# A dense attention stage whose Q and K are made transposed per pair of batches, rotated on the way out of PSUM, and scored in four 32-row groups

### Which function is being tuned?

```python
def _dense_branch(X, wqkv, wo):
    b, t, _ = X.shape                          # 8, 112, width 256
    qkv = jnp.einsum('bth,hnd->bntd', X, wqkv)  # 8 heads of 3 x 64
    Q, K, V = jnp.split(qkv, 3, axis=-1)
    pos = jnp.arange(t, dtype=X.dtype)
    Q = _rope(Q, pos, N_ROT, BASE)              # the first 32 of 64 features turn
    K = _rope(K, pos, N_ROT, BASE)
    att = jnp.einsum('bnqd,bnkd->bnqk', Q, K) / jnp.sqrt(jnp.asarray(HP, X.dtype))
    causal = jnp.tril(jnp.ones((t, t), bool))
    att = jnp.where(causal, att, -jnp.inf)
    AV = jnp.einsum('bnqk,bnkd->bnqd', jax.nn.softmax(att, axis=-1), V)
    return AV.transpose(0, 2, 1, 3).reshape(b, t, NH_D * HP) @ wo
```

### What was edited?

The weights of Q and K are copied once into a new order (`wqk1`), in the additive stage. With them one block of four matmuls of 224 columns gives Q or K of four heads for both batches of a pair, already transposed: 128 partitions are 4 heads x (16 rotating + 16 passing features), in two halves side by side. VectorE multiplies a block straight from PSUM by cosines and by sines (`turns`, which are made early from `angles` by two transposes and six scaled copies; the rows that don't rotate hold 1 and 0), and GpSimd adds the two products into `QR` or `KR`. The scores of a tile are eight matmuls with 32 contracted rows and 112 columns, in four groups of 32 rows, each group with a PSUM bank of its own. The loops are gone: each engine has one written-out order over the batches, in which tile b+1 is scored while b is finished. V is copied by ScalarE instead of VectorE, the output projection and the router scores have a bank of their own, layer norm is split in two and writes where its copies were put before, and the token pick is spread over the last three batches.

```diff
+        angles = sb("angles", [T, 2, 4, 32])
+        turns = sb("turns", [128, 2, 3, T])
...
+            act.wait_ge(weights_d_in, 16 * 5)
+            for c in range(DC):
+                for k in range(2):
+                    for r in range(2):
+                        src = wqkv1[:, c, k * NH * HP:(k + 1) * NH * HP].rearrange("p (m h x) -> p m h x", m=2, x=ROT)
+                        act.activation(wqk1[:, c, k, :, r, :].rearrange("p m (h x) -> p m h x", x=16),
+                                       src[:, :, :, r * 16:(r + 1) * 16], ACT.Copy)
...
-            layer_norm(dve, 0, 3 * PAIRS, lambda: dve.wait_ge(c_a_full, B))
-            for i in range(1, PAIRS):
-                update(i)
+            norm_stats(dve, 0, 3 * PAIRS)
+            update(1)
+            norm_apply(dve, 0, 3 * PAIRS)
+            norm_stats(dve, 1, 3 * PAIRS + 1)
+            update(2)
+            update(3)
+            norm_apply(dve, 1, 3 * PAIRS + 1)
...
+        def dense_bank(p, j):
+            return ps[(0, 2, 3, 0, 2, 3)[j] if p == 0 else 0]
...
+            def make_block(p, j):
+                k, m = j % 2, j // 2
+                if j == 0:
+                    pe.wait_ge(d_xt_taken, p + 1)
+                if p == 0:
+                    if j == 3:
+                        pe.wait_ge(d_q_taken, 1)
+                elif j == 0:
+                    pe.wait_ge(d_q_taken, 4 * p)
+                    if p > 1:
+                        pe.wait_ge(d_v_taken, 2 * p)
+                else:
+                    pe.wait_ge(d_q_taken, 4 * p + j)
+                for r in range(2):
+                    for c in range(DC):
+                        last = pe.matmul(dense_bank(p, j)[:, r * 2 * T:(r + 1) * 2 * T],
+                                         wqk1[:, c, k, m, r, :], XT2[p % 2][:, c, :],
                                          start=(c == 0), stop=(c == DC - 1))
+                last.then_inc(d_q_full, 1)
...
+            def make_scores(b):
+                p, u = b // 2, b % 2
+                for s in range(2):
+                    pe.wait_ge(scores_taken[s], b)
+                for m in range(2):
+                    pe.wait_ge(d_roped, 4 * p + 2 * m + 2)
+                    for r in range(2):
+                        for h in range(4):
+                            last = pe.matmul(ps[4 + h][0:T, m * T:(m + 1) * T], QR[p % 2][32 * h:32 * h + 32, m, r, u, :],
+                                             KR[p % 2][32 * h:32 * h + 32, m, r, u, :], start=(r == 0), stop=(r == 1))
+                    last.then_inc(scores_full, 1)
...
+            turn_xn(0)
+            for j in range(4):
+                make_block(0, j)
+            make_route(0).then_inc(d_y_full, 1)
+            for u in range(2):
+                make_v(0, u)
+            for b in range(-1, B):
+                p = b // 2 + 1 + b % 2
+                more = p < PAIRS
+                if b + 1 < B:
+                    make_scores(b + 1)
+                if b >= 0:
+                    turn_probs(b, 0)
+                if more:
+                    if b % 2:
+                        turn_xn(p)
+                    else:
+                        make_block(p, 2)
+                if b >= 0:
+                    make_values(b, 0)
+                    turn_probs(b, 1)
+                if more:
+                    make_block(p, 0 if b % 2 else 3)
+                if b >= 0:
+                    make_values(b, 1)
+                if more:
+                    if b % 2:
+                        make_block(p, 1)
+                    else:
+                        make_v(p, 0)
+                if b >= 0:
+                    project(b)
+                if more and b % 2 == 0:
+                    make_v(p, 1)
...
+            take_xn(0)
+            for u in range(2):
+                take_v(0, u)
+            for b in range(-1, B):
+                p = b // 2 + 1 + b % 2
+                more = p < PAIRS
+                if b >= 0:
+                    take_probs(b, 0)
+                if more and b % 2:
+                    take_xn(p)
+                if b + 1 < B:
+                    exps(b + 1, 0)
+                if b >= 0:
+                    take_probs(b, 1)
+                    take_o(b)
+                if more and b % 2 == 0:
+                    take_v(p, 0)
+                if b + 1 < B:
+                    exps(b + 1, 1)
+                if more and b % 2 == 0:
+                    take_v(p, 1)
+        def dense_vector(dve):
+            def rope(p, j):
+                n, k = 4 * p + j, j % 2
+                dve.wait_ge(d_q_full, n + 1)
+                if n >= 2:
+                    dve.wait_ge(d_roped, n - 1)
+                bank = dense_bank(p, j)[:, 0:4 * T]
+                dve.tensor_tensor(ROTA[n % 2][:, :, :], bank.rearrange("p (n t) -> p n t", n=4),
+                                  turns[:, k, 0:1, :].to_broadcast([128, 4, T]), ALU.mult)
+                dve.tensor_tensor(ROTB[n % 2][:, :, :].rearrange("p (r u) t -> p r u t", r=2),
+                                  bank.rearrange("p (r u t) -> p r u t", r=2, u=2),
+                                  turns[:, k, 1:3, :].unsqueeze(2).to_broadcast([128, 2, 2, T]), ALU.mult)\
                    .then_inc(d_q_taken, 1)
...
+            def highest(b, m):
+                n = 2 * b + m
+                dve.wait_ge(scores_full, 2 * b + 2)
+                dve.wait_ge(probsT_full[n % RING], n // RING)
+                dve.memset(scratch[:, :], 0.0)
+                for h in range(4):
...
+            for j in range(4):
+                rope(0, j)
+            route(0)
+            for b in range(-1, B):
+                p = b // 2 + 1 + b % 2
+                more = p < PAIRS
+                norm = b // 2 + 2 if b >= 0 and b % 2 == 0 and b // 2 + 2 < PAIRS else None
+                if b >= 0:
+                    share(b, 1)
+                if b + 1 < B:
+                    highest(b + 1, 0)
+                    highest(b + 1, 1)
+                if norm is not None:
+                    norm_stats(dve, norm, 3 * PAIRS + norm)
+                if more:
+                    rope(p, 0 if b % 2 else 2)
+                if b + 1 < B:
+                    share(b + 1, 0)
+                if norm is not None:
+                    norm_apply(dve, norm, 3 * PAIRS + norm)
+                if more:
+                    rope(p, 1 if b % 2 else 3)
+                if b > 4:
+                    pick_tokens(dve, b - 5)
+                if b >= 0:
+                    if b % 2 == 0 and more:
+                        route(p)
+                    update(b)
...
+            def turn(p, j):
+                n, m = 4 * p + j, j // 2
+                dest = (QR, KR)[j % 2][p % 2]
+                pool.wait_ge(d_q_taken, n + 1)
+                if p > 1:
+                    pool.wait_ge(scores_full, 4 * (p - 1))
+                for r in range(2):
+                    last = pool.tensor_tensor(dest[:, m, r, :, :], ROTA[n % 2][:, 2 * r:2 * r + 2, :],
+                                              ROTB[n % 2][:, 2 - 2 * r:4 - 2 * r, :], ALU.add)
+                last.then_inc(d_roped, 1)
...
+            for j in range(4):
+                turn(0, j)
+            pool.memset(KBD1[:, :, :], 0.0).then_inc(d_zeroed, 1)
+            for b in range(-1, B):
+                p = b // 2 + 1 + b % 2
+                more = p < PAIRS
+                if b >= 0:
+                    norm(b, 1)
+                if b >= 0 and b % 2 == 0 and b // 2 + 2 < PAIRS:
+                    layer_norm_root(pool, 3 * PAIRS + b // 2 + 2)
+                if more:
+                    turn(p, 0 if b % 2 else 2)
+                if b + 1 < B:
+                    norm(b + 1, 0)
+                if more:
+                    turn(p, 1 if b % 2 else 3)
```

More of the change, by code:

```diff
@@ L452, in layer_norm, with norm_stats, norm_apply @@
                                   mv[:, u, 0:1], rstd[:, u:u + 1], ALU.subtract, ALU.mult).then_inc(xn_ready, 1)
+        def norm_stats(dve, pair, n):
+            for u in range(2):
+                dve.bn_stats(bn[:, u, :], X[:, 2 * pair + u, :]).then_inc(ln_step, 1)
+            dve.wait_ge(ln_step, n * 4 + 2)
+            dve.memset(scratch[:, :], 0.0)
+            for u in range(2):
+                dve.bn_aggr(mv[:, u, :], bn[:, u, :]).then_inc(ln_step, 1)
+            dve.wait_ge(ln_step, n * 4 + 4)
+            dve.tensor_scalar(var_eps[:, 0, :], mv[:, :, 1], 1e-5, None, ALU.add).then_inc(stats_ready, 1)
+        def norm_apply(dve, pair, n):
+            dve.wait_ge(rstd_ready, n + 1)
+            for u in range(2):
+                b = 2 * pair + u
+                dve.tensor_scalar(XNA[:, b, :], X[:, b, :], mv[:, u, 0:1], rstd[:, u:u + 1], ALU.subtract, ALU.mult)\
+                   .then_inc(xn_ready, 1)
         def layer_norm_root(pool, n):
@@ L1055, in list_pieces @@
             chain(pool.tensor_scalar(total_f[:, :], ends_b[0:1, 1:2], -1.0, 0.0, ALU.add, ALU.max))
```

(145 more changed lines are left out.)

223 lines of the change are left out of this document (83 added, 140 removed).

### What does the profiler show before the change?

The page is one execution under the profiler, slowest core; times in us unless marked ns, Lnnn a source line. Parts: engine busy times, 40 slices in busy tenths (PEclk is TensorE's granted clock), DMA queues, the critical chain, the costliest instruction groups (busy, mean ns, idle before and its releaser), DMA issues.

```text
span 675.8 us, 10218 instructions
## 1 busy us (share of the span) xinstructions
PE 498.5 (74%) x2493; PEld 257.3 (38%) x2493; DVE 351.9 (52%) x1320; ACT 294.5 (44%) x722; POOL 203.4 (30%) x194
## 2 busy tenths in 40 slices
PE   3778687786889999886787787058676868778634
PEld 2345354453434433561222222024334344457412
DVE  3442535425157778325999997864234250473323
ACT  1363554626430100236999998313515252252400
POOL 3233242432221000106999996410202002020100
PEclk9979899797779889897999999567797996977755
DMA  9900100000040000135000000000000000000052
GB/s 264 381 29 5 42 0 23 23 0 0 4 128 0 0 0 1 45 91 160 0 1 0 0 0 0 0 1 1 0 0 1 0 0 0 0 0 1 1 107 56
DMA packets 11317, 23.14 MB, mean 34 GB/s; under 512 B 2115, under 2 KB 9188, under 8 KB 10564
## 3 DMA queue, kind: packets, MB, share of 16 engines
q1 hardware_dynamic: 10276, 21.25, 10.6%
q10 hardware_dynamic: 1008, 1.53, 0.8%
HBM read 20.91 MB, written 1.86 MB: 34 GB/s over the span
## 4 chain that ended last, share of the span: by engine, by line
issue 46%; PE 20%; POOL 14%; DVE 8%; ACT 7%; DMA 1%; POOLq 1%; DVEq 1%; ACTq 0%; SPq 0%
POOL H L1238 6%; POOL score_sb L167 5%; ACT H L1216 5%; PE bank L1159 3%; PE bank L1180 2%; DVE weighed L1316 1%; PE front L1485 1%; PE bank L1814 1%; POOL rstd L456 1%; ACT score_sb L176 1%; PE front L1151 1%; PE bank L100 1%; DVE score_sb L133 1%; POOL KBD L514 1%; DMA Z<-z_rows 1%
## 5 line engine op out<-in xcount | busy, mean ns | idle before, releaser
L167 POOL TENSOR_TENSOR score_sb<-score_sb,recip_sb 112x500 f32<-112x500 f32 (+2 forms) x52 | 49.4, 959 | 229.0 <-DVE recip_sb L145 229.0
L1216 ACT ACTIVATE H<-H 128x1792 f32<-128x1792 f32 x68 | 108.1, 1683 | 4.0 <-DVE H L1238 4.0
L1238 POOL TENSOR_TENSOR H<-TT,FT 128x784 f32 x68 | 100.3, 1497 | 22.9 <-issue 22.4
L1180 PE MATMUL bank<-H,w_rep 128*32 128x448 f32 x544 | 67.1, 569 | 26.9 <-ACT H L1216 25.6
L176 ACT ACTIVATE score_sb<-score_sb,max_sb 112x125 f32<-112x125 f32 (+1 forms) x200 | 76.0, 383 | 24.3 <-DVE max_sb L140 24.2
L1238 DVE TENSOR_TENSOR H<-TT,front 128x1008 f32 x69 | 81.2, 1200 | 10.0 <-issue 5.7
L100 PE MATMUL bank<-consts,score_sb 112*125 112x112 f32 (+1 forms) x200 | 38.8, 325 | 40.8 <-POOL score_sb L167 40.6
L100 PEld LDWEIGHTS bank<-consts,score_sb 112*125 112x125 f32 (+1 forms) x200 | 30.1, 203 | 64.8 <-POOL score_sb L167 57.4
L456 POOL TENSOR_TENSOR rstd<-var_eps 112x2 f32<-112x2 f32 x16 | 11.1, 693 | 134.5 <-DVE var_eps L446 134.5
L186 ACT ACTIVATE probsT_sb<-bank 125x448 f32<-125x448 f32 (+2 forms) x52 | 27.3, 526 | 52.3 <-PE bank L100 51.4
L133 DVE CUSTOM_DVE_ANT_0 score_sb<-bank,MB 112x125 f32<-112x125 f32 x128 | 29.3, 284 | 24.8 <-issue 24.8
(11 more groups left out here) (227 smaller groups left out, 843.0 us busy)
## 6 DMA issues: line engine op xcount, KB each, us to landing
region<-in_ctxT SPq DMA_DIRECT2D x16, 375.0 KB, 3.6
region<-rows_dram SPq DMA_DIRECT2D x2, 1312.5 KB, 9.0
region<-in_weT SPq DMA_DIRECT2D x1, 2048.0 KB
wqkv<-in_wqkv SPq DMA_DIRECT2D x1, 1536.0 KB, 13.3
wqkvm<-in_wqkvm SPq DMA_DIRECT2D x1, 1536.0 KB, 17.7
qmask_i<-in_qmask SPq DMA_DIRECT2D x1, 1312.5 KB, 7.7
z_rows<-Z SPq DMA_DIRECT2D x2, 448.0 KB, 3.2
Z<-z_rows SPq DMA_DIRECT2D x8, 112.0 KB
```

The lines of the kernel that those rows point to most:

```text
L167: pool.tensor_tensor(self.heads(g), self.heads(g), r, ALU.mult).then_inc(self.probs_ready, 1)
L1180: last = pe.matmul(ps[4 + v][32 * q:32 * q + 32, 0:4 * T], w1_rep[:, e, :], H[v][:, e, 4 * q:4 * q + 4, :].rearrange("p k t -> p (k t)"), ...
L1216: act.activation(h, h, ACT.Tanh).then_inc(c_tanh, 1)
L1238: eng.tensor_tensor(H[v][:, e, lo:lo + n, :], t, f, ALU.add).then_inc(done, 1)
```

### How long did it take before?

| what | value |
|---|---|
| measured, median of 3 (lowest to highest) | 676.91 us (676.13 to 680.44) |
| the profiled execution, its own time | 677.56 us |
| its span in the trace | 675.8 us |
| TensorE busy over the span | 498.5 us (74%) |
| VectorE, ScalarE, GpSimd busy | 351.9 us, 294.5 us, 203.4 us |
| dense stage: its first transpose to the end of the token pick | 445.0 to 609.2 us |
| MoSA stage, from there to the end of the span | 66.6 us |

### What was predicted before the run?

The prediction took TensorE to set the dense stage's pace, together with waits in single buffers. Gains of 36 us (pairs) and 6 us (end), minus 3 us of costs, made 39 us: 638 us, 622 to 658 in 8 of 10 cases.

### Did it help?

| | before | after |
|---|---|---|
| measured, median (lowest to highest) | 676.52 us (673.86 to 680.44) | 622.49 us (621.34 to 623.97) |
| span of the profiled execution | 675.8 us | 620.2 us |
| dense stage, its first transpose to the first one of MoSA | 444.96 to 608.5: 163.5 us | 441.21 to 551.0: 109.8 us |
| MoSA stage, from there to the end | 67.3 us | 69.2 us |

The spans differ by 55.6 us, and the dense stage accounts for 53.7 of them. Of the rest, 4.4 us lie ahead of the stage that the change rewrites: the first score matmul of the first stage starts at 26.4 us before and at 22.0 us after.

What follows compares the result with a forecast made beforehand.

Steps and rivals of the forecast that it cites:

- The waits: Dense stage, per pair: most of TensorE's 10 us of waits in single buffers should go, 4 us kept for the blocks' one bank.
- The work left per pair: Dense stage: TensorE's 30.16 busy us per pair fall to some 24 us.
- The work removed: TensorE work per pair of the dense stage: about 1.1 us less for Q and K, 2.4 for their transposes, 2.6 for scores.
- Transposes of Q and K: Dense stage, TensorE: these transposes vanish, 2.4 us less per pair.
- Q and K as blocks: Dense stage, TensorE: 16 passes of 512 columns (8.9 us) become 32 of 224, about 1.1 us less per pair.
- Scores: Dense stage, per pair: half the columns, a quarter of the time again if four row groups run together; 4.1 to 1.5 us.
- The last pair: Last stretch, 21.2 us: some 10 us of uncovered token pick mostly disappear when spread over the last batches, 6 us gained.
- The start: Weight copies, new transposes before the additive loop and a longer start before the first rotation: about 3 us lost.
- the three pairs: Dense stage: a pair takes 28 us instead of 40.30, 12 us less, three times: 36 us gained.
- The feared case: Dense stage: softmax stands behind rotations waiting for one bank; a batch needs 22 us, not 14; about 690 us; slower: 0.04.

### Why was the prediction right in direction, and short by 15 us?

The measured 622.49 us lie just inside the stated range of 622 to 658, at its lower edge. The direction was right; the size came out 15 us over the forecast (54.0 us gained, 39 forecast), and two errors of opposite sign, told below, nearly offset each other in it; the rest of the miss is mostly the start of the stage.

**The main cause.** The dense stage got 53.7 us shorter (163.5 to 109.8 us) mainly because TensorE stands less and keeps its full clock for that reason: it stands for 17.1 us of the stage instead of 38.9, and the granted clock of the stage is 0.94 instead of 0.85. Of the 21.7 us that it stands less, 16.7 were waits for a softmax's shares (the exponentials times the reciprocal of their sum, made by GpSimd), which are gone since the scores of batch b+1 are made before batch b is finished. With the same instructions, but each batch scored in its own turn, the kernel took 672.96 us against 622.49, nearly the 676.5 of before; two batches then took 37.0 us instead of 24.6, 6.6 us of it standing and 5.7 us the same matmuls at a granted clock of 0.82. That order looks ahead less than the old kernel did, however; with the look-ahead cut only where the old loop cut it, between two pairs, 16.6 us were lost (639.13 us). What the clock alone cost shows in the old kernel with useless matmuls put into its waits for shares: it took 668.14 us, 8.0 less, at a clock of 1.00 in a loop turn. The removed TensorE work (transposes of Q and K, cheaper scores) is the smaller part: put back alone, it cost 14.2 us. Writing out the old loops alone changed nothing (676.69 against 676.15 us). With the cut and the old work together 24.3 of the 54.0 us were lost (646.74 us); the rest stays with both put back, and no run shows which of the other changes brings it.

**The waits: right.** The prediction saw that TensorE was idle for 10 of 40.3 us per pair and kept 4 of them for the one bank of the blocks. The three pairs measured 4.3, 3.1 and 2.0 us, 8.0 of these 9.4 us waits for the rotation out of that bank. It put all ten microseconds down to single buffers, though; half of them were the wait for a pair's first shares.

**The work left per pair: mis-sized.** The prediction took the 30.16 busy microseconds of a loop turn as work, subtracted what the change removes and got 24; the second and third pair measured 21.5 and 21.6. The granted clock of the old stretch was 0.87, and the prediction left it out. Some 3 of the 30 us were the same work at half speed: eight passes for Q and K took 5.21 us behind the waits and 3.69 us later in the same turn. Filling those waits with useless matmuls in the old kernel brought the clock to 1.00 and took 8.0 us off. The Trainium skill, "TensorE: Matmul & The Clock Gate", section "What's actually happening", says that the default state of the clock is the slow one and that activity releases it; here the trace agrees, as work added to a wait made the kernel faster.

**The work removed: less than promised.** Transposes of Q and K: 2.4 us per pair, as predicted. Q and K as blocks: 8.9 to 6.9 us, but 1.5 us of that is clock; at full clock 7.4 became 6.9 us, 0.5 less where 1.1 were predicted. Scores: 2.6 us were promised and 1.6 came (4.1 to 2.5 us). The prediction's count was wrong there: a pair's scores are 64 passes of 112 columns where they were 16 of 224, twice the columns and not half, and only four groups side by side make them cheaper. Together some 4.5 of the promised 6.1 us came; of the other 4.2 busy us that a pair lost, some 3 are the clock.

**The last pair: the gain did not come.** The prediction counted 10 us of token pick that nothing covered, and 6 us of gain from spreading it. In the trace before, the last projection ran from 606.6 to 608.5 us and the pick ended at 609.2: TensorE was busy beside it and waited 0.5 us for its end, so there was little to win. The stretch from the last pair's first scores on in fact got longer, 20.2 to 25.0 us. It now holds the end of batch 5 as well, which the old order finished before these scores; a batch's softmax has only one other batch to hide behind, and then none; and TensorE's clock falls again (0.50 from 546.6 to 550.4 us, the lower of its two levels, 1.2 GHz). The output projection (eight passes) in the timeline after:

```profile
522.18 1.98 PE L1638 MATMUL front<-wo,O 128*112 128x256 f32 x8
...
538.83 3.53 PE L1638 MATMUL front<-wo,O 128*112 128x256 f32 x8 [0.64 <-ACT O L1714]
...
546.61 3.75 PE L1638 MATMUL front<-wo,O 128*112 128x256 f32 x8 [0.64 <-ACT O L1714]
```

**The start: wrong sign.** Three microseconds of loss were counted for the weight copies, the new transposes and a longer start. The way to the first scores fell from 23.2 to 14.35 us instead. Half of that is standing: the new start waits once, 0.6 us for the copy of the transposed input, where the copies and transposes of before left TensorE idle for 5.1. The other half is busy time (18.1 to 13.7 us). What was put ahead of the stage costs 0.6 us.

**In sum:** the prediction had 36 us for the three pairs, 6 of gain at the end and 3 of loss at the start. The pairs and the end together gave 45.0 us against 42 (49.8 up to the last pair's first scores, minus 4.8 behind them). That this is so near is in part luck: the clock, which the prediction left out, made up for a token pick that was covered already. The start gave 8.8 us, less the 0.6 ahead of the stage, where 3 of loss were counted: that is most of the 15 us. The feared case, a batch of 22 us behind the rotations, did not come: two batches took 24.6 us.

**Still open:** how much of what remains, with the look-ahead cut and the old work back (646.7 us against 674.5), each bank and each copy of the old stage is worth.

### What carries over to other kernels?

Read the granted clock beside the busy time before you call busy time work: a stretch at 0.87 with waits in it hides a second loss behind the first, and closing the waits gives back both. Put the next item's first matmul ahead of the present item's last ones on every engine's list, so that each softmax has another batch's matmuls to hide behind; writing loops out is only the means. The end of such a pipeline has nothing to look ahead to, and there both losses come back.

### What did the runs show of the hardware?

- Added matmuls can shorten a kernel: 120 that nobody reads, in waits of up to 3.5 us, took it from 676.15 to 668.14 us, at a granted clock of 1.00 instead of 0.87 in a loop turn. In the kernel with the look-ahead cut between pairs, added work cost 7.1 busy us in the stage instead of 11.3, as the granted clock rose from 0.84 to 0.89 while TensorE stood as long (24.0 and 23.6 us).
- A wait need not be long for the clock to fall. In the last pair of the kernel after no single wait of TensorE is over 0.9 us, and the clock still falls to half (projections of 3.53 and 3.75 us against 1.98); the pair from 455.55 us, with waits of up to 1.7 us, keeps 1.00.
- Four groups of 32 rows, each with a bank of its own, ran sixteen matmuls of 112 columns (each is two records) in 1.05 us, 66 ns each; eight with 128 rows took 1.74 us, 218 ns each: 3.3 times. The Trainium skill, "TensorEngine Tiling (Array Packing)", section "Theoretical Speedup", gives up to four times; the trace comes near it.
